# An LSTM with residual on one core: input weights loaded first, x beside them on a second queue

## What was changed

SyncE issues Wx directly after h0. The four blocks of x go to ScalarE's queue, as eight transfers of 16 partitions each (one for each sequence, 128 KB), issued as ScalarE's first work. SyncE then waits until all of these have landed before it issues b, Wh and the other blocks of x. VectorE takes the maxima of three quarters of Wx, then of x, then of the last quarter of Wx; the split of x moves behind the scales of Wx, and the maximum of Wh's first quarter moves between the third and the fourth part of Wx's split.

```diff
@@ SyncE
             sp.dma_start(h0_rows[:, :], h0).then_inc(s_small_in, 16)
-            for blk in range(SCALED):
-                load_x(blk, s_x_first)
             for k in range(K):
                 sp.dma_start(wx_raw[:, k, :], wx[k * P:(k + 1) * P, :]).then_inc(s_wx_in[k], 16)
+            sp.wait_ge(s_x_first, 16 * N)
             sp.dma_start(b_raw[:, :], b.unsqueeze(0).broadcast_to([P, GATES * H])).then_inc(s_bias_in, 16)
@@ ScalarE
+            for n in range(N):
+                act.dma_start(x_rows[n * ST:(n + 1) * ST, 0:SCALED, :],
+                              x[n, 0:SCALED * ST, :].rearrange("(s t) d -> t s d", t=ST)).then_inc(s_x_first, 16)
             act.wait_ge(s_consts, 4)
@@ VectorE
-            dve.wait_ge(s_x_first, 16 * SCALED)
+            for k in range(K - 1):
+                w_most(WX, k, wx_raw, s_wx_in)
+            dve.wait_ge(s_x_first, 16 * N)
             chain(most_of(x_most[:, :], x_rows[:, 0:SCALED, :], AX.X))
             chain(clamp(x_most[:, :]))
             chain(exponent(x_power[:, :], x_most[:, :]))
             inverse(x_scale[:, :], x_power[:, :]).then_inc(s_x_first_scale, 1)
-            for k in range(2):
-                w_most(WX, k, wx_raw, s_wx_in)
-            dve.wait_ge(s_x_first_scale, 1)
-            nc.vector.tensor_copy(scale_new[:, :], x_scale[:, AHEAD:SCALED]).then_inc(s_x_scale, 1)
-            for blk in range(AHEAD):
-                x_low(blk, XT_BANKS[blk])
             dve.wait_ge(s_small_t, 1)
             most_of(most[:, H0:H0 + 1], p_set[:, 0:K * N], AX.X)
-            w_most(WX, 2, wx_raw, s_wx_in)
-            chain(w_most(WX, 3, wx_raw, s_wx_in))
+            chain(w_most(WX, K - 1, wx_raw, s_wx_in))
             w_whole(WX)
@@ VectorE, behind the scales
+            dve.wait_ge(s_x_first_scale, 1)
+            nc.vector.tensor_copy(scale_new[:, :], x_scale[:, AHEAD:SCALED]).then_inc(s_x_scale, 1)
+            for blk in range(AHEAD):
+                x_low(blk, XT_BANKS[blk])
+            for k in range(K - 1):
+                wx_split(k)
             w_most(WH, 0, wh_raw, s_wh_in)
-            for k in range(K):
-                wx_split(k)
+            wx_split(K - 1)
             w_most(WH, 1, wh_raw, s_wh_in)
```

## The computation

```python
# x (8, 512, 512), cond (8, 512), Wx (512, 2048), Wh (512, 2048), b (2048), all fp32
xW = jnp.einsum('ntd,dg->ntg', x, Wx) + b
c0 = jnp.zeros_like(h0)                       # h0 = cond
def step(carry, xw_t):
    prev_h, prev_c = carry
    a = xw_t + prev_h @ Wh
    i, f, o = sigmoid(a[:, :Hd]), sigmoid(a[:, Hd:2*Hd]), sigmoid(a[:, 2*Hd:3*Hd])
    g = jnp.tanh(a[:, 3*Hd:])
    next_c = f * prev_c + i * g
    next_h = o * jnp.tanh(next_c)
    return (next_h, next_c), next_h
_, hs = jax.lax.scan(step, (h0, c0), jnp.swapaxes(xW, 0, 1))
return x + jnp.swapaxes(hs, 0, 1)
```

## Where the time went without the edit

| | us |
|---|---|
| median of 3 runs | 1960.82 |
| the profiled execution, its own time | 1964.48 |
| its span | 1962.7 |
| VectorE starts the maximum of x | 13.09 |
| VectorE has the largest of Wx (one small reduction) | 26.74 |
| SyncE issues the other twelve blocks of x | 9.19 to 42.52 |
| SyncE issues the first 20 seed transfers | from 47.40 |
| VectorE begins the last part of Wh's split | 64.38 |
| VectorE adds the product of h0 to the seeds | 68.47 |
| TensorE starts the first step | 69.89 |

### Its profile

How to read it: one execution, slowest core, us unless ns; L and a number is a source line. 1 busy time by engine, 2 the same in 40 slices (tenths; PEclk the granted TensorE clock), 3 DMA queues, 4 the chain that set the end, 5 groups by cost and what they waited for, 6 DMA issues and landing times.

```text
span 1962.7 us, 156978 instructions
## 1 busy us (share of the span) xinstructions
PE 1439.0 (73%) x67598; PEld 1096.9 (56%) x67598; DVE 1404.1 (72%) x7858; ACT 946.7 (48%) x3846; POOL 1.2 (0%) x9
## 2 busy tenths in 40 slices
PE   3577777777777777777777777777777777777764
PEld 1455555555555555555555555555555555555554
DVE  7567777777777777777777777777777777776665
ACT  3344444444544544445445444444444444444444
POOL 0000000000000000000000000000000000000000
PEclk9799999999999999999999999999999999999999
DMA  7211111111111211111111111111111111111110
GB/s 262 80 35 44 40 46 43 52 45 43 43 43 43 53 43 43 43 43 44 52 43 46 40 37 42 44 37 44 37 37 46 40 37 47 36 35 49 39 28 11
DMA packets 79681, 93.78 MB, mean 48 GB/s; under 512 B 4760, under 2 KB 70296, under 8 KB 78496
## 3 DMA queue, kind: packets, MB, share of 16 engines
q1 hardware_dynamic: 79648, 93.36, 17.5%
HBM read 17.84 MB, written 8.39 MB: 13 GB/s over the span
## 4 chain that ended last, share of the span: by engine, by line
PE 52%; DVE 33%; ACT 7%; issue 6%; DMA 1%; SPq 1%; DVEq 0%; ACTq 0%
PE rec L348 52%; DVE products L766 9%; DVE turned L751 8%; ACT gates L523 7%; DVE summed L758 4%; DVE h_win L789 4%; DVE h_win L781 2%; DVE gates L774 2%; DVE h_now L782 2%; SPq L270 1%; DVE most_parts L647 1%; DVE wx_lo L591 0%; DMA x_rows<-in_x_dram 0%; DMA seeds<-staged 0%; DVE x_most L647 0%
## 5 line engine op out<-in xcount | busy, mean ns | idle before, releaser
L348 PE MATMUL rec<-wh_parts,h_win 128*32 128x128 f16 x65536 | 1013.3, 220 | 476.1 <-DVE h_win L789 467.4
L348 PEld LDWEIGHTS rec<-wh_parts,h_win 128*32 128x32 f16 x65536 | 937.6, 97 | 653.0 <-issue 649.0
L523 ACT ACTIVATE gates<-summed 128x64 f32<-128x64 f32 x1024 | 262.4, 256 | 512.1 <-DVE summed L758 512.1
L751 DVE STREAM_TRANSPOSE turned<-rec 128x128 f32<-128x128 f32 x1024 | 324.6, 317 | 162.6 <-PE rec L348 113.4
L537 ACT ACTIVATE b_raw_then_rows<-h_win 128x64 f16 (+1 forms) x512 | 249.0, 486 | 319.8 <-DVE h_win L789 319.5
L766 DVE SCALAR_TENSOR_TENSOR products<-gates 128x48 f32<-128x48 f32 x1024 | 208.7, 204 | 121.0 <-ACT gates L523 121.0
L481 ACT ACTIVATE rec<-seeds 128x128 f32 (+1 forms) x1026 | 273.0, 266 | 7.3 <-DVE seeds L742 7.3
L529 ACT ACTIVATE tanh_c<-gates 128x16 f32<-128x16 f32 x1024 | 212.1, 207 | 131.6 <-DVE gates L774 131.6
L758 DVE TENSOR_TENSOR summed<-turned 128x64 f32<-128x64 f32 x1024 | 228.6, 223 | 17.4
L781 DVE TENSOR_TENSOR h_win<-products,tanh_c 128x16 f16<-128x16 f32 x1024 | 180.1, 176 | 78.6 <-ACT tanh_c L529 73.8
L335 PE MATMUL p_proj<-wx_hi,xt_hi 128*128 (+1 forms) x500 | 195.8, 392 | 5.2 <-DVE wx_lo L591 5.2
(11 more groups left out here) (108 smaller groups left out, 355.3 us busy)
## 6 DMA issues: line engine op xcount, KB each, us to landing
seeds<-staged SPq DMA_DIRECT2D x512, 128.0 KB
x_rows<-in_x_dram SPq DMA_DIRECT2D x32, 256.0 KB
out_dram<-b_raw_then_rows SPq DMA_DIRECT2D x32, 256.0 KB
seeds<-in_L_cond_Wx_dram SPq DMA_DIRECT2D x4, 1024.0 KB, 14.0
seeds<-in_L_cond_Wh_dram SPq DMA_DIRECT2D x4, 1024.0 KB, 23.3
b_raw_then_rows<-in_L_cond_b_dram SPq DMA_DIRECT2D x1, 1024.0 KB, 18.3
h_rows<-in_cond_dram SPq DMA_DIRECT2D x1, 16.0 KB
```

Of the source, the lines that this page charges most:

```text
L348: m = nc.tensor.matmul(to[j * ROWS:(j + 1) * ROWS, :].rearrange("p (g f) -> p g f", g=GATES), window(win, k, q), by_gate(w)[:, k, :, q * C ...
L523: nc.scalar.activation(gates[cut][:, 0:GATES * GC], summed[cut][:, :], ACT.Tanh, scale=unit_reg).then_inc(s_gates[cut], 1)
L751: nc.vector.transpose(turned[u % 2][:, cut * GATES:(cut + 1) * GATES, :], rec[cut][:, 0:HALF].rearrange("p (g f) -> p g f", g=GATES)).then ...
```

## On the chip

Change in run time: +0.46%.

| | before | after |
|---|---|---|
| median of 5 runs, us | 1960.01 (1958.73 to 1961.88) | 1968.63 (1966.04 to 1971.33) |
| ratio, 95% interval | | 1.0046 (1.0034 to 1.0058) |
| the profiled execution, its own time | 1964.48 | 1971.33 |
| its span | 1962.7 | 1969.5 |
| VectorE adds the product of h0 to the seeds (the end of VectorE's part of the setup) | 68.47 | 75.66 |

The change made the kernel slower by 8.6 us. In the profiled executions that sum comes 7.2 us later and the span is 6.8 us longer, so the loss lies in the setup and the steps behind it did not get slower.

The account below looks back on a forecast made before the run. The prediction took SyncE's transfer queue, through the seeds' landing, to end the setup of about 69 us. Wx and x in near 18.3 us, restart near 20.5 us: roughly 1 us won, VectorE agreeing; 1959.6 us, range 1956.5 to 1963.0.

Parts of the forecast that it names:

- The step that x and Wx are both in near 18.3 us: Setup transfers: x (1.05 MB, 5.0 us) and Wx (4.19 MB, 10.0 us) share the engines from about 3.3 us.
- The step that the transfer queue ends the setup, so that a faster VectorE alone wins nothing: Setup's end: seed rows land last at 68.35 us, VectorE idle 3.35 us; moving the byte stream up wins roughly 1 us.
- The step that VectorE is 1 us earlier, 25.9 against 26.9 us with Wx's largest found and x split: VectorE's setup: x in at 18.3 us, maxima and chain end near 24.0 us, three x splits add 1.9 us.
- The way to the other side: Setup queue: narrow x last at 21.5 us or later, queue empty over 2 us, near 1963.5 us; slower by over 0.2% 0.08.

## Afterwards

### Why the prediction was wrong

The prediction was 1959.6 us, no change; measured were 1968.63 us against 1960.01, ratio 1.0046 (1.0034 to 1.0058).

**The main cause: x comes 10 us later, and the new order that is to hide this costs time itself.** VectorE can start on x at 23.06 us instead of 13.09, because x moves beside Wx on the same transfer engines instead of ahead of it. With the new transfers alone, and VectorE's order as before, the kernel took 1971.53 us against 1961.91, ratio 1.0046 (1.0032 to 1.0060): the same loss as the whole change. There VectorE's last split of Wh ends at 74.45 instead of 65.12 us, and the setup ends straight behind it, with no wait for a transfer. With VectorE's new order alone, and the transfers as before, the kernel took 1965.81 us against 1961.91, ratio 1.0020 (1.0010 to 1.0030); its last split ends at 67.88 us. The two losses do not add up: in the whole change the new order fills the time before x with three maxima of Wx, and the last split ends at 69.64 us, 4.5 us late. Those 4.5 us are 1.5 us by which the largest of Wx is ready later (28.44 against 26.90 us), 1.0 us more of waiting for TensorE and the splits of x, 1.9 us, that moved behind.

That this chain decides most of the loss is shown by two kernels. With seven small transfers added to the change ahead of the later x blocks, the seeds were not waited for, and the kernel took 1965.85 us, 5.1 us over the 1960.78 us of the kernel before. With the hold taken out of the change (SyncE's wait for x ahead of b and Wh), the last split ended at 69.54 us, the seeds came only some 0.3 us behind TensorE's product, and the kernel still lost 6.2 us (1967.07 against 1960.86 us).

**The step that x and Wx are both in near 18.3 us failed.** The mis-sized term is x: 1.05 MB was put at 5.0 us by a rate of 209 GB/s, read where x had part of the engines and Wx the rest. The two together took from about 2.2 to 21.5 us, 19.3 us; with 10.0 us for Wx (alone it moved at 426 GB/s) x costs 9.3 us. x was in at 23.04 us, and the last quarter of Wx landed at 22.88 us by its completion records, against 22.60 us in the kernel before: x lost 10 us and Wx won nothing. Put behind Wx on one queue, the eight narrow transfers moved 140 GB/s with full engines, 7.5 us for x; put in four wide ones beside Wx, x was in at 21.89 us. No form of it beside or behind Wx came before 21.6 us. The transfer of x in the kernel before, 9.5 us long in the chain of waits, would have been the better price here, though part of Wx moved in that time too.

The reason that x comes last is in the packets. x and Wx have 512 each, x of 2 KB and Wx of 8 KB, and by 12 us ScalarE's queue had moved 323 packets and SyncE's 320 (0.54 and 2.24 MB; both counts hold some packets of 4 bytes). The Trainium skill, "DMA: Bandwidth & Descriptors", section "Queues, rings and completion order", says that each transfer engine takes turns between the queues, packet by packet. The trace agrees: the waits for the first three quarters of Wx end at 8.09, 13.15 and 17.84 us, some 4.9 us apart, while Wx alone, at 426 GB/s, needs 2.5 us a quarter.

**The step that the transfer queue ends the setup, so that a faster VectorE alone wins nothing, failed.** It rested on 3.35 us for which VectorE waited for seeds in one profiled execution. Of these some 1.2 us are TensorE's product of h0, which has to be waited for anyway, so 2.1 us were left for the seeds. And that execution took 1964.48 us, 4.5 us over the median of its kernel; the other profiled execution with these transfers and this order, with only h0 on another queue, waited 2.62 us and lay 2.5 us over its median. With VectorE's new order alone, all transfers as before, the setup ended with VectorE's chain and TensorE's product behind it. VectorE's last split came 2.8 us later there than in the kernel before; had the 2.1 us been there in every execution, this would have cost some 0.7 us, and it cost 3.9 (1965.81 against 1961.91 us). So the slack is not in the typical execution, as far as these times tell: no execution of the kernel before near its median was profiled.

**The step that VectorE is 1 us earlier, 25.9 against 26.9 us with Wx's largest found and x split, failed in two terms.** x at 23.06 instead of 18.3 us; and TensorE, which now transposes x between the largest of Wx and its broadcast, so that VectorE waits 1.47 instead of 0.47 us there, which the prediction left out. The splits of x, 1.9 us moved behind, were counted rightly. The first term is the transfers' doing; the second and the splits show with the old transfers as well, where the last split of Wh ended at 67.88 us (65.12 before). The waits for the single quarters of Wx cost nothing, as they lie before x is in.

**The way to the other side was named, and priced too low.** x last, and a queue empty for over 2 us, is what the trace shows: next to no byte moves between about 21.5 and 24 us, 2.5 us where the forecast had put 2.2. That the sizes are close is luck: the forecast counted 2.2 us from issue to movement, while b, issued at 23.06 us, moved from about 24.0 us, 1 us later; the rest is the 1 us from x's last packet (begun at 22.0 us) to the end of the wait for it, which was not counted. Without the hold the kernel took 1967.07 us, so it is worth some 1.6 us (2.4 us when each is taken against the kernel before beside it), not separated by its intervals. The price of 1963.5 us counted the queue alone and left out that VectorE waits for the same x; a chance of 0.08 for slower was too small for a change that puts the first operand of the chain beside four times its bytes.

**What stays open.** How the last 2 to 3 us of the loss divide between the hold and the pace of the later transfers. With the hold the sum waited for the seeds by 6.02 us, and by 4.54 and 4.75 us with x behind Wx and with wide transfers of x; in the kernel with the seven small transfers and in that with the new transfers alone, both with the hold, it did not wait, and their x blocks moved faster (1.38 and 1.44 us a block against 1.76). So the wait in the profiled execution of the change, which lay 2.7 us over its median, is partly its own. What sets the pace was not found: neither a second queue nor how far apart the engines run explains it.

### What to carry to other kernels

The operand that starts the longest chain goes first, and alone: here, beside another of as many packets and four times its bytes, it was in only when that one was. Two transfers that share the engines are to be priced together, from the bytes and packets of both; a rate read in a stretch that two transfers shared prices neither. Work that is moved to fill a wait also moves what stood behind it: here the new order cost 3.9 us with the old transfers. A wait in one profiled execution is not yet slack of the kernel: what other engines need in the same time comes off it, and the execution's time has to be held against the median; here it lay 4.5 us above.

### What the runs showed of the hardware that was not expected

- Two queues moved as many packets in the same time although the packets differ in size: 320 and 323 packets in the first 12 us, 2.24 and 0.54 MB. The operand in small packets so got a fifth of the bytes (0.54 of 2.78 MB).
- Transfers of x whose outermost dimension is the 8 sequences keep the 16 engines only 0.53 busy, and each leaves eight completion records. The Trainium skill, "DMA: Bandwidth & Descriptors", section "Why a DMA increments its semaphore by 16 and not by 1", states that the slowest dimension sets how many engines a transfer uses; the trace agrees.
- Such half-wide streams do not have one pace. The twelve later x blocks moved at 157 to 163 GB/s in the kernel before and at 201 to 204 GB/s in the kernel with the new order alone, with the same transfers; the slices of 2 us (0 to 80 us) of the latter:

```profile
GB/s 8 44 202 261 237 309 422 426 418 426 426 410 434 414 426 303 185 202 204 204 204 201 203 204 57 31 147 130 131 135 140 151 145 48 0 27 146 97 12 0
```

- Full engines do not mean full rate: the share was 0.99 to 1.05 at 271 to 282 GB/s with x and Wx mixed, 1.08 at 140 GB/s with the narrow x transfers alone, and 1.02 at 426 GB/s with Wx alone.
